# A four-layer graph network on 8 cores: contractions padded to 128 rows, weight rounding moved to VectorE, a new order of work and of PSUM banks

## What was changed

- The tiles of the two small contractions get 128 rows, with zeros in the rows added: factorsT (21 rows) and ones_rows with brel (33 rows). Each distance and bias matmul then contracts over 128 rows.
- The rounding of the late weights and of their sums moves from ScalarE to VectorE, the first in four pieces, and GpSimd subtracts piece by piece.
- The weight w1 is loaded straight into w_ext[1] by a DMA of its own, so ScalarE doesn't copy it.
- The last graph's second tile is stored from ScalarE's queue, its first tile from SyncE's.
- keep_warm is gone (7, 3 and 3 matmuls), and all engines have a new order of the same steps; products stand in other PSUM banks. (A function shift for VectorE is added and not called.)

```diff
 
 SUBTRACT = [["pe", "pe", "pe", "pool"],
             ["pe", "pool", "pool", "pool"]]
+
+
+PIECES = [(0, 4), (4, 7), (7, 10), (10, 13)]
 
...
-        row_select = sb("row_select", [33, P])
-        ones_rows = sb("ones_rows", [33, P], F32R)
-        brel = sb("brel_parts", [33, NT * P], F32R)
+        row_select = sb("row_select", [P, P])
+        ones_rows = sb("ones_rows", [P, P], F32R)
+        brel = sb("brel_parts", [P, NT * P], F32R)
...
-        factorsT = per_graph("factorsT", [TERMS, 2 * N], F32R)
+        factorsT = per_graph("factorsT", [P, 2 * N], F32R)
...
-            sp.dma_start(cst[:, EARLY:SPLIT], consts[:, EARLY:SPLIT]).then_inc(sem("consts"), 16)
+            sp.dma_start(w_ext[1][:, 0:P], consts[:, EARLY:EARLY + P]).then_inc(sem("w1_loaded"), 16)
+            sp.dma_start(cst[:, EARLY + P:SPLIT], consts[:, EARLY + P:SPLIT]).then_inc(sem("consts"), 16)
...
-            for t in range(NT):
-                sp.wait_ge(sem("l3_last_out"), t + 1)
-                sp.dma_start(out[B - 1][:, t, :], y_out[B - 1][:, t, :]).then_inc(sem("stored"), 16)
+            sp.wait_ge(sem("l3_last_out"), 1)
+            sp.dma_start(out[B - 1][:, 0, :], y_out[B - 1][:, 0, :]).then_inc(sem("stored"), 16)
...
-            def keep_warm(name, n):
-
-                pe.wait_ge(sem(emptied[name][0]), emptied[name][1])
-                for _ in range(n):
-                    pe.matmul(bank_of[name][:, 0:P], ones[:], ones[:], start=True, stop=True)
-
...
-                    pe.wait_ge(sem("w_copy"), a + 1)
+                    pe.wait_ge(*((sem("w_copy"), 1) if a == 0 else (sem("w1_loaded"), 16)))
...
-            spread(0, 1, 0, name="A"); spread(0, 0, 0, name="B"); project(0, 0, name="C"); project(0, 1, name="D")
...
-            spread(1, 1, 0, name="H"); spread(1, 0, 0, name="A"); keep_warm("E", 7); turn_scores(0, 0, 3, name="B")
...
-            back01(0, 3, name="D"); project(1, 2, name="F"); keep_warm("E", 3); spread(1, 1, 2, name="F")
...
-            turn_scores(1, 1, 2, name="A"); keep_warm("E", 3); turn_x2(0, name="H"); aggregate(1, 2, name="A")
...
-            gate_low(1, 3); bias_rel(0, name="F"); bias_rel(1, name="G"); bias_rel(2, name="H"); bias_rel(3, name="D")
-            relate(0, name="E"); convolve_root(0); convolve_root(1); relate(1, name="B"); back2(3, t=0, name="E")
-            convolve3(0); turn_h(2, name="B"); back2(3, t=1, name="C"); convolve3(1); convolve_root(2)
-            relate(2, name="B"); turn_h(3, t=0, name="F"); convolve3(2); relate(3, t=0, name="F")
-            convolve_root(3, t=0); turn_h(3, t=1, name="G"); relate(3, t=1, name="G"); convolve_root(3, t=1)
+            spread(0, 1, 0, name="F"); spread(0, 0, 0, name="D"); project(0, 0, name="B"); project(0, 1, name="A")
+            project(0, 2, name="H"); project(0, 3, name="G"); spread(0, 1, 1, name="C"); spread(0, 0, 1, name="F")
+            turn_scores(0, 2, 0, name="D"); spread(0, 0, 2, name="H"); turn_scores(0, 3, 0, name="G")
+            turn_scores(0, 1, 0, name="B"); spread(0, 1, 2, name="C"); turn_scores(0, 0, 0, name="A")
+            turn_scores(0, 2, 1, name="E"); place_bias(name="F"); spread(0, 1, 3, name="B"); spread(0, 0, 3, name="A")
+            aggregate(0, 0, name="D"); turn_scores(0, 1, 1, name="G"); turn_scores(0, 0, 1, name="A")
+            back01(0, 0, name="H"); turn_scores(0, 3, 1, name="E"); turn_scores(0, 1, 2, name="F")
...
+            back2(2, name="G"); gate_high(1, 3); gate_low(1, 3); turn_h(1, name="E"); bias_rel(0, name="A")
+            convolve_root(0); relate(0, name="B"); relate(1, name="D"); bias_rel(1, name="H"); back2(3, name="E", t=0)
+            convolve_root(1); back2(3, name="D", t=1); convolve3(0); turn_h(2, name="B"); convolve3(1)
+            bias_rel(2, name="F"); relate(2, name="B"); turn_h(3, name="C", t=0); convolve_root(2); convolve3(2)
+            turn_h(3, name="H", t=1); bias_rel(3, name="A"); convolve_root(3, t=0); relate(3, name="C", t=0)
...
-                act.activation(factorsT[g][:], place["factors", g, None][0:TERMS, :], ACT.Copy).then_inc(sem("l2_factorsT"), 1)
+                act.activation(factorsT[g][0:TERMS, :], place["factors", g, None][0:TERMS, :], ACT.Copy).then_inc(sem("l2_factorsT"), 1)
...
-            def split_weights():
-                act.wait_ge(sem("late_consts"), 16)
-                act.activation(w_hi[:], w_raw[:], ACT.Copy).then_inc(sem("w_hi"), 1)
-
-            def copy_weights(a):
-
-                act.wait_ge(sem(("w0_loaded", "consts")[a]), 16)
-                act.activation(w_ext[a][:, 0:P], c(f"w{a}"), ACT.Copy).then_inc(sem("w_copy"), 1)
-
-            def round_sums():
-
-                act.wait_ge(sem("w_sum"), 1)
-                act.activation(sum_hi[:].rearrange("p (j d) -> p j d", d=P), sums, ACT.Copy).then_inc(sem("sum_hi"), 1)
+            def copy_weights():
+
+                act.wait_ge(sem("w0_loaded"), 16)
+                act.activation(w_ext[0][:, 0:P], c("w0"), ACT.Copy).then_inc(sem("w_copy"), 1)
 
             def split_bias():
 
...
-                               c("brel")[0:33, :].unsqueeze(1).broadcast_to([33, NT, P]), ACT.Copy).then_inc(sem("brel_hi"), 1)
+                               c("brel").unsqueeze(1).broadcast_to([P, NT, P]), ACT.Copy).then_inc(sem("brel_hi"), 1)
...
-            leaky(0, 0, 2); sums_out(0, 0); exps(0, 0, 1); leaky(0, 1, 2); split_weights(); exps(0, 1, 1)
-            exps(0, 3, 1); exps(0, 2, 1); exps(0, 2, 2); copy_weights(1); copy_x1T(0); leaky(0, 0, 3); sums_out(0, 1)
...
+            copy_weights(); copy_he(0, 0); copy_he(0, 1); leaky(0, 1, 0); copy_he(0, 2); copy_he(0, 3); leaky(0, 0, 0)
+            leaky(0, 1, 1); exps(0, 1, 0); exps(0, 3, 0); exps(0, 2, 0); exps(0, 0, 0); leaky(0, 0, 1); exps(0, 2, 1)
+            leaky(0, 0, 2); sums_out(0, 0); exps(0, 1, 1); leaky(0, 1, 2); exps(0, 0, 1); exps(0, 3, 1)
+            leaky(0, 0, 3); exps(0, 1, 2); exps(0, 2, 2); sums_out(0, 1); copy_x1T(0); leaky(0, 1, 3); copy_he(1, 0)
...
+            act.wait_ge(sem("l3_last_out"), NT)
+            act.dma_start(out[B - 1][:, 1, :], y_out[B - 1][:, 1, :]).then_inc(sem("stored"), 16)
...
-            def split_weights(k0, k1):
-
-                gp.wait_ge(sem("w_hi"), 1)
+            def split_weights(piece):
+
+                k0, k1 = PIECES[piece]
+                gp.wait_ge(sem("w_hi"), piece + 1)
                 step = 2 * P
...
+                gp.wait_ge(sem("w1_loaded"), 16)
                 gp.wait_ge(sem("w_ext0"), 2)
                 for r, side in enumerate("lr"):
-                    last = gp.tensor_tensor(wa[:, r, :], c("w1"), c(f"a1{side}"), ALU.mult)
+                    last = gp.tensor_tensor(wa[:, r, :], w_ext[1][:, 0:P], c(f"a1{side}"), ALU.mult)
...
+                link(gp.memset(factorsT[g][:].bitcast(F32), 0.0))
...
-            constants(0); constants(1); constants(2); constants(3); set_up(); extend1(); root(0, 0)
-            split_weights(0, 4); add_bias1(0); split_weights(4, 7); shift(0, 0, 3); shift(0, 1, 3); root(0, 1)
-            split_weights(7, 10); add_bias1(1); split_weights(10, 13); root(0, 2); sum_weights(); add_bias1(2)
-            shift(1, 0, 1); shift(1, 1, 1); root(0, 3); low_sums(); add_bias1(3); shift(1, 1, 2); shift(1, 0, 2)
-            root(1, 0); h1_zero(0); shift(1, 1, 3); shift(1, 0, 3); root(1, 1); distance_factors(0); x2_bias(0)
-            h1_zero(1); x2_bias(1); h1_zero(2); root(1, 2); distance_factors(1); x2_bias(2); h1_zero(3); root(1, 3)
-            distance_factors(2); x2_bias(3); distance_factors(3); root(2, 0); root(2, 1); root(2, 2); root(2, 3, t=0)
-            root(2, 3, t=1); root(3, 0); root(3, 1); root(3, 2); root(3, 3, t=0); root(3, 3, t=1)
+            constants(3); constants(2); set_up(); extend1(); root(0, 0); split_weights(0); constants(1)
+            shift(0, 0, 3); root(0, 1); shift(0, 1, 3); split_weights(1); split_weights(2); root(0, 2); add_bias1(0)
+            split_weights(3); shift(1, 0, 1); shift(1, 1, 1); root(0, 3); add_bias1(1); sum_weights(); shift(1, 1, 2)
+            shift(1, 0, 2); root(1, 0); add_bias1(2); add_bias1(3); shift(1, 1, 3); shift(1, 0, 3); root(1, 1)
...
+            def round_weights(piece):
+
+                k0, k1 = PIECES[piece]
+                if piece == 0:
+                    dve.wait_ge(sem("late_consts"), 16)
+                dve.tensor_copy(w_hi[:, k0 * 2 * P:k1 * 2 * P], w_raw[:, k0 * 2 * P:k1 * 2 * P]).then_inc(sem("w_hi"), 1)
+
+            def round_sums():
+
+                dve.wait_ge(sem("w_sum"), 1)
+                dve.tensor_copy(sum_hi[:].rearrange("p (j d) -> p j d", d=P), sums).then_inc(sem("sum_hi"), 1)
+
...
-            extend0(1); first_edges(0); extend0(0); maxima(0, 1, 0, t=0); maxima(0, 0, 0, t=0); first_edges(1)
-            maxima(0, 1, 0, t=1); maxima(0, 0, 0, t=1); edges0(1); floors(0, 0); maxima(0, 0, 1); pads(0); edges0(2)
-            edges0(3); maxima(0, 1, 1); maxima(0, 0, 2); floors(0, 1); edges1(0); maxima(0, 1, 2); extend_bias()
```

(112 more changed lines are left out.)

43 lines of the change are left out of this document (removed).

## The computation

```python
def reference(x, adj, ...):
    # L0: graph attention, 4 heads of 32
    h = x @ W;  e = leaky(h @ a1 (rows) + h @ a2 (columns), 0.2);  attn = softmax(where(adj > 0, e, -9e15));  out = attn @ h
    x = _layernorm(x + out)
    # L1: the same with scores = leaky(s_left + s_right + adj * we, 0.2), its own weights and bias,
    #     out = leaky(x + agg + bias, 0.5)
    x = _layernorm(x + out)
    # L2: conv1 (1 tap), bn, relu, conv2 (17 taps over the nodes), bn, relu(. + x) -> x_conv
    s = x @ w_se.T + b_se                              # 3 features
    dist = sq[:, :, None] + sq[:, None, :] - 2.0 * einsum('bnd,bmd->bnm', s, s)
    A = exp(-dist);  x_nmp = A @ relu(x @ w_msg.T + b_msg)
    # a GRU cell on concat(x_conv, x_nmp) with state x: gates r, z, n
    x = _layernorm(x + (1 - z) * n + z * x)
    # L3: h = layer_norm(x, gamma, beta)
    #     out = x + relu((adj @ h) @ W_rel + b_rel + h @ W_root)
    x = _layernorm(x + out)
```

## The kernel as it stood

| | before |
|---|---|
| time, median of 3 | 130.55 us (130.37 to 130.74) |
| span of the profiled execution, slowest core | 129.4 us |
| spans of the 8 cores | 127.7 to 129.4 us |
| mean granted TensorE clock, cores | 0.987 to 0.997 |
| PE busy | 118.0 us (91%) |
| VectorE busy | 95.9 us (74%) |
| ScalarE busy | 85.0 us (66%) |
| GpSimd busy | 64.8 us (50%) |
| chain that ended last | PE 68%, DVE 10%, POOL 8%, DMA 4%, issue 3%, ACT 3% |

### Its profile

The page is one execution under the profiler, slowest core; times in us unless marked ns, Lnnn a source line. Parts: engine busy times, 40 slices in busy tenths (PEclk is TensorE's granted clock), DMA queues, the critical chain, the costliest instruction groups (busy, mean ns, idle before and its releaser), DMA issues.

```text
span 129.4 us, 3159 instructions; the slowest of 8 cores (127.7 to 129.4 us)
## 1 busy us (share of the span) xinstructions
PE 118.0 (91%) x1052; PEld 102.8 (79%) x1052; DVE 95.9 (74%) x369; ACT 85.0 (66%) x196; POOL 64.8 (50%) x165
## 2 busy tenths in 40 slices
PE   6979999999899999997999999999999999999810
PEld 6958969967778786775777989999999899998700
DVE  0289999896966888898769997507377887789751
ACT  3029999999899799959997746206263315763730
POOL 4000450299999989996995445103000620047770
PEclk9999999999999999999999999999999999999997
DMA  3899983332000000000000000000000000000031
GB/s 78 180 289 292 315 292 120 81 103 67 3 0 5 0 3 5 0 0 0 5 0 0 0 5 3 0 0 8 0 0 0 0 0 5 0 0 0 0 126 43
DMA packets 3760, 6.56 MB, mean 51 GB/s; under 512 B 416, under 2 KB 2592, under 8 KB 3616
## 3 DMA queue, kind: packets, MB, share of 16 engines
q1 hardware_dynamic: 3456, 6.09, 15.7%
q10 hardware_dynamic: 288, 0.26, 1.1%
HBM read 5.83 MB, written 0.52 MB: 49 GB/s over the span
## 4 chain that ended last, share of the span: by engine, by line
PE 68%; DVE 10%; POOL 8%; DMA 4%; issue 3%; ACT 3%; POOLq 0%; ACTq 0%; DVEq 0%
DMA cst<-in_consts 4%; POOL w_lo L793 4%; PE bank_C L331 3%; PE bank_B L447 3%; PE bank_B L439 2%; PE bank_B L438 2%; DVE stat L955 2%; PE bank_C L313 2%; PE bank_B L313 2%; ACT area L619 2%; PE bank_E L439 2%; PE bank_E L447 2%; PE bank_E L438 2%; DVE area L964 2%; PE bank_A L331 1%
## 5 line engine op out<-in xcount | busy, mean ns | idle before, releaser
L612 ACT ACTIVATE area<-area,he 128x256 f32<-128x256 f32 x64 | 27.1, 507 | 1.7 <-DVE small L1009 1.7
L842 POOL TENSOR_SCALAR area<-area,small 128x256 f32<-128x256 f32 x32 | 15.2, 500 | 1.5 <-DVE small L1026 1.5
L864 POOL TENSOR_TENSOR stat<-stat,mhalf 128x2 f32<-128x2 f32 (+2 forms) x18 | 13.5, 749 | 1.5
L858 POOL TENSOR_SCALAR stat<-stat 128x2 f32<-128x2 f32 (+1 forms) x5 | 1.0, 192 | 22.8 <-DVE stat L958 22.6
L793 POOL TENSOR_TENSOR w_lo<-w_raw,w_hi 128x256 fp32r<-128x256 f32 x13 | 9.7, 780 | 0.0
L863 POOL TENSOR_SCALAR stat<-stat 128x2 f32<-128x2 f32 (+1 forms) x13 | 2.8, 215 | 8.2 <-DVE stat L958 7.4
L827 POOL TENSOR_TENSOR brz<-cst 128x2 f32<-128x2 f32 x1 | 0.2, 194 | 12.1 <-DMA cst<-in_consts 12.1
L313 PE MATMUL bank_B<-cst,area 128*128 128x128 f32 x24 | 5.4, 278 | 0.7 <-POOL area L842 0.4
L547 PE MATMUL bank_H<-ones 128*128 128x128 f32 x20 | 4.4, 412 | 1.0 <-DVE ones L1193 1.0
L1009 DVE CUSTOM_DVE_ANT_0 area<-adj,bank_D 128x256 f32<-128x256 f32 x12 | 4.3, 417 | 1.2 <-PE bank_D L294 1.2
L1009 DVE DVE_READ_ACCUMULATOR2_ANT small<- 128x1 f32 x64 | 5.2, 82 | 0.0
(11 more groups left out here) (503 smaller groups left out, 444.7 us busy)
## 6 DMA issues: line engine op xcount, KB each, us to landing
w_raw<-in_consts SPq DMA_DIRECT2D x1, 1664.0 KB, 12.8
adjT<-in_adjT SPq DMA_DIRECT2D x4, 256.0 KB, 3.6
adj<-in_adj SPq DMA_DIRECT2D x3, 256.0 KB, 6.1
cst<-in_consts SPq DMA_DIRECT2D x1, 697.0 KB, 8.1
x<-in_x SPq DMA_DIRECT2D x4, 128.0 KB, 8.2
xT<-in_xT SPq DMA_DIRECT2D x3, 128.0 KB, 6.1
out<-area SPq DMA_DIRECT2D x3, 128.0 KB, 2.7
adj<-in_adj SPq DMA_DIRECT2D x2, 128.0 KB, 5.3
```

What stands on the lines that cost most here:

```text
L612: last = act.activation(low[g][:, hp, t, h, :], sc[g][:, hp, t, h, :], ACT.Prelu, bias=he[g][:, t, at:at + 1], alpha=SLOPE)
L842: last = gp.tensor_scalar(low[g][:, hp, t, h, :], low[g][:, hp, t, h, :], 1.0, small[a][g][:, 2, at:at + 1], ALU.mult, ALU.add)
L864: last = gp.tensor_tensor(rstd, var, mhalf[:, 0:kinds * n].rearrange("p (k t) -> p k t", k=kinds), ALU.pow)
```

## Measured

New time over old: 0.9966, so close to no change.

| | before | after |
|---|---|---|
| time, median of 7 | 130.55 us (130.35 to 130.74) | 130.24 us (129.73 to 130.38) |
| ratio of the times | | 0.9966 (0.9951 to 0.998) |
| span of the profiled execution | 129.4 us | 128.2 us |
| PE, VectorE, ScalarE, GpSimd busy | 118.0, 95.9, 85.0, 64.8 us | 115.0, 100.3, 81.4, 70.0 us |

The account below looks back on a forecast made before the run. It took TensorE to bound the kernel from about 64 us, and four nearly full engines the attention layers before. Sum: 130.55 - 0.8 - 0.2 (padding) - 1.2 (attention) = 128.3 us, between 125.8 and 131.0.

Parts of the forecast that it names:

- nothing for the store: End of the kernel: storing the last tile from another queue was counted as zero.
- ScalarE's relief: Attention stage: ScalarE loses the 3.0 us rounding of the late weights, which VectorE takes over; part of the 1.2 us.
- in the late stage only TensorE's list counts: From about 64 us on, TensorE is all but saturated (8.00 busy in 80:88), so only a shorter TensorE list helps.
- The padding's term: Late stage: 0.8 us for four graphs' distance matmuls, plus an estimated 0.2 us for the 33-row bias matmuls.
- The prediction's mechanism: Distance matmuls: the excess of 0.43 over 0.24 us comes from entering and leaving a partial row count.
- The attention term: Attention layers: 1.2 us for dropped fillers (2.9 us, partly becoming waiting), ScalarE's lost rounding and GpSimd's earlier shift.
- Dropping the fillers: Attention stage: 13 filler matmuls take 2.9 us, but part of that only becomes waiting for GpSimd's shift.
- GpSimd's shift would come sooner: Attention stage: the last graph's shift waits behind fewer weight subtractions; counted within the 1.2 us.
- ScalarE's 7.64 of 8 us: Attention stage: the 3.0 us rounding was said to sit where ScalarE is nearly full, 7.64 of 8 us.
- The forecast's rival: Rounding on VectorE between first graph's moments and normalisation delays the next layer, ending near 131.5 us; slower 0.17.

## Afterwards

### Why the prediction was wrong

The forecast was 128.3 us by three terms: 1.0 us for the padding, 1.2 us for the attention layers, nothing for the store. The direction was right and the size far off: the kernel took 130.24 us beside 130.55. These are the stretches of the profiled executions, as medians over the cores (us):

| stretch | before | padding alone | changed, clock kept | changed, clock lost | changed, writes at the start |
|---|---|---|---|---|---|
| start to first aggregate | 17.6 | 17.35 | 18.3 | 18.4 | 18.55 |
| first to last aggregate (attention layers) | 51.6 | 51.7 | 50.2 | 51.1 | 49.6 |
| to the last gate pass (layer L2) | 43.85 | 42.3 | 43.5 | 43.5 | 42.65 |
| to the end (layer L3) | 15.55 | 15.3 | 14.5 | 14.5 | 14.5 |

**Main cause: writes of constants and zeros on GpSimd's busy path.** Padding to 128 rows needs zeros in the added rows. GpSimd writes them, 0.53 us a graph, behind the 0.17 us of constants that it wrote before too. In the kernel before, all constants were written at the start, where GpSimd waits for a load. The new order moved those of graphs 1 and 0 ahead of the shift that TensorE waits for until 33.6 us and ahead of the distance factors that it waits for until 75.6 us (core 6). With only these writes (two calls) moved back to the start the changed kernel took 127.77 us instead of 130.24, 2.5 us less, which is more than the 1.9 us by which the forecast was off. The prediction summed TensorE's list and ScalarE's relief, and never priced what the change adds to GpSimd, although GpSimd's 7.83 busy of 8 us stood in the same row as the others. The step that failed is this missing term, which stood at nothing, and with it the step that in the late stage only TensorE's list counts: in layer L2 TensorE now waits 1.1 us for GpSimd. That the forecast comes within 0.5 us of the kernel with its writes at the start is partly luck, since its other terms were off too, as follows.

**The part through the clock.** One of the two delays leaves TensorE without work for 1.9 us. Behind it, in half of the core records, the granted clock falls to 0.5, the lower of the two levels, 1.2 GHz. Stretches of 2 us average over the fall and the return; in the stretches of 1 us at 35 and 36 us the clock of this core is 0.50:

```profile
34.00:36.00 2.00, 2.00 (x23) 1.05 (x25) 1.31 (x3) 1.70 (x5) 2.00 (x4) 0.59 0.00 0
36.00:38.00 2.00, 2.00 (x20) 0.80 (x12) 1.89 (x10) 0.73 (x3) 2.00 (x4) 0.55 0.40 93
```

This is core 6 of the changed kernel in stretches of 2 us (busy PE, PEld, DVE, ACT, POOL, then the clock, the DMA share and GB/s). The 32 aggregate matmuls take 3.45 us there instead of 1.86. The time is that of the slowest of eight cores, and each run had at least one such core. With seven filler matmuls in the hole no core fell, and the kernel took 129.64 us. So about 0.5 us of the loss went this way (0.6 from the times, 0.4 from their ratios to the kernel before). The intervals of the two ratios, 0.9951 to 0.998 and 0.9908 to 0.9955, just overlap; the core records, 28 of 56 against 0 of 80, are the firmer evidence. The Trainium skill, "TensorE: Matmul & The Clock Gate", section "What's actually happening", says that the throttled state is the default and that activity releases it. The trace agrees in so far as the clock of core 6 is below 1.00 only behind its longest hole and in the last 8 us, where TensorE is busy for 2.85 us; but three of the eight cores had the same hole, 1.9 us, and kept their clock. A low clock was no rival in the prediction, although the change took out the fillers that had covered this hole.

**The padding's term was too small.** With the padding alone the kernel before fell from 130.68 to 129.06 us, 1.6 us and not 1.0. I had compared the time of a 21-row pair with that of two full matmuls, 0.43 against 0.24 us. The step into the pair and the first matmul behind it are longer too: 0.38 us a pair from start to start. The prediction's mechanism, that the excess lies in entering and leaving the partial row count, is borne out: the steps at the pair are 0.20 to 0.23 us, while 33-row matmuls among themselves have the 0.12 us of full ones. The Trainium skill, "TensorE: Matmul & The Clock Gate", section "Why this matters for your kernels", has a single matmul of 32 rows take the time of one of 128. The trace agrees for matmuls among their like; among full ones the runs show a 21-row pair 0.38 us dearer, so for a mixed list the measurement decides.

**The attention term had the wrong contents.** Dropping the fillers counts for nothing by itself: the kernel before without them took 130.63 us beside 130.68, since the matmul behind them starts when GpSimd's shift ends, 34.03 us against 34.09. They had filled a wait. That GpSimd's shift would come sooner, having fewer subtractions ahead, was right: counted from the first aggregate it starts after 12.7 us instead of 14.4, and after 11.9 with the writes at the start, although four subtractions now take 3.99 us and not 3.39. The prediction took ScalarE's 7.64 of 8 us from the stretch at 48 to 56 us, but the rounding lay at 22.9 to 25.9 us, where ScalarE is busy for all of 8 us; so the relief came where ScalarE is fuller still. The stretch from the first to the last aggregate did shrink, from 51.6 to 50.2 us where the clock held. However, the first aggregate starts later, at a median of 18.35 us over the cores, against 17.6, for which the forecast had no term; no run looked for the cause. How much of the shorter stretch is ScalarE's relief and how much the order was not tried alone. Behind the last gate pass the changed kernel is 1.0 us faster than before, of which the padding alone gives 0.25; this too the forecast did not have, and with the last store back on SyncE's queue the stretch stayed at 14.5 us, so the new order is the likely cause, not shown alone.

**Layer L2.** The prediction took the padding's gain there as banked. From the end of the last aggregate to that of the last gate pass the kernel before takes 43.85 us, padding alone 42.3, and the changed kernel 43.5. Its TensorE waits 0.40 us for the low part of the folded weights and 0.72 us for the second graph's factors; before, it waited for nothing there. With the 3.0 us in which GpSimd computes that low part cut to a quarter (the other three quarters left out), in the changed kernel with seven fillers, the time fell by 1.2 us to 128.40 and this stretch to 42.5. The forecast's rival, the rounding on VectorE between moments and normalisation, was not the cause: with the casts left where they are and only the writes of constants and zeros moved, the kernel took 127.77 us. The casts take 2.8 us in all, and the first normalisation waits for GpSimd's root.

**The store.** Zero was right, as far as these runs can tell: with the last tile stored from SyncE's queue again the changed kernel took 130.11 us, beside 130.24.

### What to carry to other kernels

Padding is not free where the zeros are written: price the writes on the engine that does them, and put them where that engine waits anyway. Here the same four writes, 1.4 us in all, cost nothing in a wait of 9 us, and 2.5 us where they stood ahead of steps that TensorE waited for. When several engines are full in the same stretch, make a sum for each of them, and read a filler matmul's worth from what ends the idle time behind it, not from its busy time. If the time is that of the slowest core, look at all cores' clocks: a hole that lowers the clock on some of them sets the time for all.

### What the runs showed of the hardware

- Whether a hole lowers the clock is not told by its length alone. In the changed kernel the clock fell in 28 of 56 core records; in the profiled execution the hole was 1.89 to 1.91 us on all eight cores and five of them lost their clock. In the kernel before without fillers, with holes of 1.85 to 2.02 us, it fell in 1 of 72. With holes of 1.06 to 1.09 us it fell in 0 of 32. What else decides was not settled.
- Going to another row count and back costs about 0.38 us for a pair of 21-row matmuls among full ones, as the starts showed (0.86 us against 0.48); 33-row matmuls behind each other have the step of full ones, 0.12 us.
- VectorE's cast of 768 columns took 0.55 us with GpSimd idle. Beside GpSimd's subtractions one such cast took 0.55 us again, and the subtraction that began with it 1.16 us instead of the median 0.73; the next one took 1.08 us itself. The Trainium skill, "SBUF — State Buffer", section "Terms", has the two engines share a pair of ports, held by one for a whole instruction while the other waits; these durations agree with it, but no run took one of them away.
